# Router and last layer norm taken by groups into the attention loops, loop ends interleaved with the feed-forward work, scores and maxima reordered on TensorE

**Profiler page.** How to read it: one execution, slowest core, us unless ns; L and a number is a source line. 1 busy time by engine, 2 the same in 40 slices (tenths; PEclk the granted TensorE clock), 3 DMA queues, 4 the chain that set the end, 5 groups by cost and what they waited for, 6 DMA issues and landing times.

```text
span 559.2 us, 10233 instructions
## 1 busy us (share of the span) xinstructions
PE 472.5 (84%) x3829; PEld 362.1 (65%) x3829; DVE 282.4 (50%) x822; ACT 191.5 (34%) x376; POOL 181.0 (32%) x303
## 2 busy tenths in 40 slices
PE   1577899998826999989999999999289868897887
PEld 1343556555526888979999999998146545655466
DVE  3626666666453766162333323336856748563441
ACT  1343444444422544321122111222034545636621
POOL 8712202022004001064143133774510245645420
PEclk9989999999955899999999999999768979667789
DMA  8668753411000001010110103000341605100001
GB/s 246 155 221 268 160 154 91 127 42 28 2 1 1 0 2 39 1 38 2 39 39 0 38 0 77 1 1 18 96 128 36 147 19 145 30 14 2 1 21 56
DMA packets 37294, 34.70 MB, mean 62 GB/s; under 512 B 18177, under 2 KB 29057, under 8 KB 37249
## 3 DMA queue, kind: packets, MB, share of 16 engines
q1 hardware_dynamic: 35136, 33.05, 22.2%
q10 hardware_dynamic: 2112, 1.05, 0.7%
HBM read 20.85 MB, written 13.24 MB: 61 GB/s over the span
## 4 chain that ended last, share of the span: by engine, by line
PE 71%; DVE 13%; ACT 5%; issue 4%; DMA 3%; POOL 3%; SPq 1%; DVEq 0%; ACTq 0%; POOLq 0%
PE bank L1387 20%; PE bank L1274 7%; PE bank L1226 6%; PE bank L1381 5%; PE bank L1383 5%; PE bank L1382 5%; PE bank L1244 3%; ACT pT L648 3%; PE bank L1250 3%; DVE negmax L892 3%; PE bank L1257 3%; PE bank L1225 3%; PE bank L1301 2%; PE bank L1491 2%; DMA ctxT<-in_ctxT 1%
## 5 line engine op out<-in xcount | busy, mean ns | idle before, releaser
L1387 PEld LDWEIGHTS bank<-w2b,hid 128*128 128x128 f32 x1024 | 119.8, 192 | 2.7 <-issue 0.5
L1387 PE MATMUL bank<-w2b,hid 128*128 128x128 f32 x1024 | 121.0, 276 | 0.0
L892 DVE TENSOR_REDUCE negmax<-bank 128x4 fp32r<-128x480 f32 x128 | 83.6, 657 | 63.8 <-PE bank L1226 62.8
L1226 PE MATMUL bank<-kd,qs 128*128 128x480 f32 x128 | 71.3, 561 | 6.0 <-DVE negmax L892 3.6
L648 ACT ACTIVATE pT<-bank 120x512 f32<-120x512 f32 x128 | 67.0, 600 | 26.7 <-PE bank L1250 17.8
L730 ACT ACTIVATE hid<-bank 128x512 f32<-128x512 f32 x48 | 28.7, 598 | 112.7 <-PE bank L1383 110.9
L1381 PE MATMUL bank<-xh,w1h 128*128 128x512 f32 x128 | 54.4, 425 | 1.5 <-DVE hid L1058 1.5
L1274 PE MATMUL bank<-pT,vb 120*18 120x128 f32 x1024 | 46.6, 306 | 9.5 <-ACT pT L648 9.1
L551 POOL TENSOR_TENSOR x_all<-x_all,ytmp 128x512 f32<-128x512 f32 x24 | 30.9, 1289 | 73.3 <-DVE ytmp L1064 67.4
L468 POOL COPY vb<-vals 120x128 f32<-120x128 f32 x32 | 9.4, 297 | 139.1 <-PE bank L1274 130.4
L1383 PE MATMUL bank<-xh,w1l 128*128 128x512 f32 x128 | 51.3, 400 | 0.0
(11 more groups left out here) (201 smaller groups left out, 700.9 us busy)
## 6 DMA issues: line engine op xcount, KB each, us to landing
qs<-qx SPq DMA_DIRECT2D x32, 192.0 KB
kd<-kx SPq DMA_DIRECT2D x128, 45.0 KB
qx<-qh SPq DMA_DIRECT2D x16, 256.0 KB, 3.0
kx<-hid SPq DMA_DIRECT2D x3, 720.0 KB, 6.6
qx<-ql SPq DMA_DIRECT2D x8, 256.0 KB, 3.7
w1b<-in_w SPq DMA_DIRECT2D x8, 256.0 KB, 2.6
w2b<-in_w SPq DMA_DIRECT2D x8, 256.0 KB, 3.1
kx<-yo_all SPq DMA_DIRECT2D x2, 960.0 KB, 8.9
```

What stands on the lines that cost most here:

```text
L892: V.tensor_reduce(negmax[:, g, :, MAXROW], SQ[(5 * b + g) % 2][:, 0:J * S2].rearrange("p (j k) -> p j k", j=J), X, ALU.max, negate=True).t ...
L1226: T.matmul(dst, qs[b // TT % 2][:, g, b % TT, :], kd[b % 3][:, g, :, :].rearrange("p j k -> p (j k)"), start=(l == 1), stop=True).then_inc ...
L1387: last = T.matmul(bank[s % 2][:, b * D:(b + 1) * D], hid[s % 2][:, k, b * P:(b + 1) * P], w2b[s // TG][:, k, :], start=(k == 0), stop=(k = ...
```

**Timings so far.**

- times of 3 runs: 563.00, 555.39, 561.75 us; median 561.75
- profiled execution: 560.94 us, span 559.2 us, mean granted TensorE clock 0.904
- PE busy: 472.5 us (84%)
- PEld busy: 362.1 us (65%)
- DVE busy: 282.4 us (50%)
- ACT busy: 191.5 us (34%)
- POOL busy: 181.0 us (32%)

**Computes.**

```
x: 16 tiles of 128 x 128;  ctx: 16 tiles of 120 x 128
x = x + attention0(layernorm(x), ctx)          16 heads of 8, integer mask, biases
x = x + experts(layernorm(x))                  router: softmax(x @ Wr), best 2 of 8, capacity 640 a expert;
                                               h = relu(x @ W1[e]) @ W2[e], 128 -> 512 -> 128, times its gate
x = x + attention1(layernorm(x), ctx)          values and output layer-normed with gain and bias
x = x + gelu(layernorm(x) @ w1 + b1) @ w2 + b2 128 -> 512 -> 128
```

**Modification.** In the first attention GpSimd now computes the reciprocal deviation of groups 0 to 2 inside the loop (pooled_rstd, some 17 chained small operations), ScalarE normalises them, TensorE turns groups 0 and 1 and takes their logits, and GpSimd splits them into high and low parts. The two last turns of both loops are unrolled into a tail in which the four `up` steps of the next layer's first group stand between the last attention steps. Groups 2 and 3 of the router are turned and taken during expert stages 0 and 1; the gates are counted from stage 2 on. The values' deviations move from VectorE and ScalarE to GpSimd. In the second attention the statistics of a group of the last layer norm are taken by GpSimd together with the next group of the output norm, only group 0 is turned inside the loop, and the third group's statistics are taken by VectorE with the last output norm; the turns of the last two groups stand inside `down`. Queries of a group are normalised one turn earlier. In both loops scores 1 stand ahead of the output projection, and three of the four max_rows matmuls move from the start of the next turn to behind scores 3 of this one. The store of the second layer's keys waits two turns.

```diff
@@ -184,7 +184,7 @@
 
         N_LD_V, N_LD_K, N_LD_W, N_LD_F = 2, 4, 7, 8
         N_POOL_CONST = 25
-        IN_LOOP = (0, 2)
+        IN_LOOP = (2, 1)
         KEYS, CHUNK = B * S2, TT * S2
         V_BANKS = (0, 2, 3, 4, 5, 6, 7, 0)
         K1_BANKS = (2, 3, 4, 5)
...
@@ -205,8 +205,8 @@
 
         def tiles_turned_at(l, i):
 
-            n = (i - 8 - 3 * l) // 4
-            return n if (i - 8 - 3 * l) % 4 == 0 and 0 <= n < IN_LOOP[l] else None
+            n = (i - 8 - 5 * l) // 4
+            return n if (i - 8 - 5 * l) % 4 == 0 and 0 <= n < IN_LOOP[l] else None
 
         def tiles_turned_before(l, i):
 
...
@@ -317,13 +317,14 @@
                 store_queries(0)
                 spread_queries(0)
                 if l == 0:
-                    sp.wait_ge(k_low[1], TG)
-                    store_keys(1, 0, KEYS)
                     sp.wait_ge(k_stored[0], 96)
                 for i in range(-1, B - 3):
                     if i >= 0:
                         spread_keys(i + 3)
                     if l == 0 and i == 1:
+                        sp.wait_ge(k_low[1], TG)
+                        store_keys(1, 0, KEYS)
+                    if l == 0 and i == 2:
                         late_loads()
                     if l == 0 and i in (3, 5):
                         load_expert((i - 3) // 2, (i - 3) // 2)
...
@@ -434,8 +438,11 @@
                                             ALU.add, ALU.mult).then_inc(a["q_tile"], 1)
 
             def output_rstd(n):
+
                 pool.wait_ge(at[1]["out_stat"], TT * n + TT)
-                pooled_rstd(4, st_all, slice(TT * n, TT * n + TT), y_rstd)
+                if n:
+                    pool.wait_ge(x_stat, TT * n)
+                pooled_rstd(4, st_all, slice(TT * max(n - 1, 0), TT * n + TT), y_rstd)
 
             def output_added(n):
                 group = slice(TT * n, TT * n + TT)
...
@@ -444,16 +451,12 @@
                 pool.wait_ge(x_biased, TG + n + 1)
                 nc.gpsimd.tensor_tensor(x_all[:, group, :], x_all[:, group, :], yo_all[:, group, :], ALU.add).then_inc(x_updated, 1)
 
-            def tiles_rstd(n):
-                pool.wait_ge(x_stat, TT * n + TT)
-                pooled_rstd(5, st_all, slice(TT * n, TT * n + TT), ln[1]["rstd"])
-
             def last_bias(n):
                 group = slice(TT * n, TT * n + TT)
-                if n < TG - 1:
+                if n < 2:
                     pool.wait_ge(ln[1]["tile"], n + 1)
                 else:
-                    pool.wait_ge(ln[1]["last_tile"], 1)
+                    pool.wait_ge(ln[1]["last_tile"], n - 1)
                 nc.gpsimd.tensor_tensor(x_all[:, group, :], x_all[:, group, :], wide(b2_b[:, :], [P, TT, D], 1), ALU.add).then_inc(f_bias, 1)
 
             def attention(l):
...
@@ -484,29 +487,39 @@
                 bias(0)
                 bias(1)
                 for i in range(B - 2):
-                    if group_turned_at(i + 1) is not None:
-                        queries(l, group_turned_at(i + 1))
-                        bias(group_turned_at(i + 1))
+                    if group_turned_at(i + 2) is not None:
+                        queries(l, group_turned_at(i + 2))
                     values(i + 2)
+                    if i in (1, 5):
+                        bias(2 + i // 5)
                     if l == 0 and i in (9, 11):
                         split_expert(0, (i - 9) // 2)
                     if l == 1 and group_after(i + 2, 6) is not None:
                         output_rstd(group_after(i + 2, 6))
                     if l == 1 and group_after(i + 2, 8) is not None:
                         output_added(group_after(i + 2, 8))
-                    if l == 1 and group_after(i + 2, 9) is not None:
-                        tiles_rstd(group_after(i + 2, 9))
-                    if l == 1 and group_after(i + 2, 11) is not None:
-                        last_bias(group_after(i + 2, 11))
-
-            attention(0)
-
-            for tg in range(TG):
+                    if l == 1 and group_after(i + 2, 13) is not None:
+                        last_bias(group_after(i + 2, 13))
+                    if l == 0 and group_after(i + 2, 6) is not None:
+                        n = group_after(i + 2, 6)
+                        pool.wait_ge(a["out_stat"], TT * n + TT)
+                        pooled_rstd(2, st_all, slice(TT * n, TT * n + TT), ln[0]["rstd"])
+                    if l == 0 and group_after(i + 2, 10) is not None:
+                        split_tiles(group_after(i + 2, 10))
+
+            def split_tiles(tg):
                 group = slice(tg * TT * P, (tg + 1) * TT * P)
                 pool.wait_ge(ln[0]["T_ready"], tg + 1)
                 nc.gpsimd.tensor_copy(xh[:, group], xnT_all[:, group]).then_inc(x_round, 1)
                 pool.wait_ge(x_round, tg + 1)
                 nc.gpsimd.tensor_tensor(xl[:, group], xnT_all[:, group], xh[:, group].bitcast(F32), ALU.subtract).then_inc(x_split, 1)
+
+            attention(0)
+            power(0, slice(B - TT, B))
+            split_tiles(2)
+            split_tiles(3)
+            pool.wait_ge(v_stat, B)
+            pooled_rstd(1, st_v, slice(0, B), v_rstd)
 
             def normalised_values(n, part):
 
...
@@ -565,9 +578,9 @@
             attention(1)
 
             output_added(2)
-            tiles_rstd(2)
-            power(0, slice(B - TT, B))
-            power(1, slice(B - TT, B))
+            power(1, slice(B - 2 * TT, B))
+            last_bias(1)
+            power(2, slice(B - TT, B))
             last_bias(2)
             last_bias(3)
 
...
@@ -675,14 +694,10 @@
                         n = group_after(i, 7)
                         act.wait_ge(y_rstd, n + 1)
                         normalised_group(yo_all[:, TT * n:TT * n + TT, :], yo_all, 4, n).then_inc(y_norm, 1)
-                    if l == 1 and i < B + 1 and group_after(i, 10) is not None:
-                        normalised_tiles(1, group_after(i, 10))
-
-            def turned_all(l):
-                s = ln[l]
-                for tg in range(TG):
-                    act.wait_ge(s["turned"], tg + 1)
-                    nc.scalar.copy(xnT_all[:, tg * TT * P:(tg + 1) * TT * P], bank[2 * l + tg % 2][:, :]).then_inc(s["T_ready"], 1)
+                    if l == 1 and group_after(i, 12) is not None:
+                        normalised_tiles(1, group_after(i, 12))
+                    if l == 0 and group_after(i, 7) is not None:
+                        normalised_tiles(0, group_after(i, 7))
 
             act.wait_ge(ld_k, 16 * N_LD_K)
             act.wait_ge(c_pool, 1)
...
@@ -719,6 +728,13 @@
                 for k in range(KT):
                     act.wait_ge(m_up[k], s + 1)
                     nc.scalar.activation(hid[s % 2][:, k, :], bank[4 + k][:, :], ACT.Relu).then_inc(m_relu[k], 1)
+                    if s == 0 and k == 0:
+                        oT_copies[0](B - 1)
+                    if s == 2 and k == 1:
+                        act.wait_ge(r_logit, 1)
+                        nc.scalar.activation(pr[:, :, :], ra[:, :, :], ACT.Exp).then_inc(r_exp, 1)
+                if s < 2:
+                    turned_tiles(0, 2 + s, bank[2])
                 if s:
                     keep(s - 1)
             keep(2 * TG - 1)
...
@@ -930,11 +949,13 @@
                         norm_o(i - 2)
                     if there(i - 3):
                         tile_stat(i - 3)
-                    if l == 1 and group_after(i, 9) is not None:
-                        n = group_after(i, 9)
+                    if l == 1 and group_after(i, 10) is not None:
+                        n = group_after(i, 10)
                         dve.wait_ge(x_updated, n + 1)
                         for b in range(TT * n, TT * n + TT):
                             V.bn_stats(st_all[:, b, :], x_all[:, b, :]).then_inc(x_stat, 1)
+                    if l == 0 and i < B and group_after(i, 10) is not None:
+                        kept_logits(group_after(i, 10), bank[0])
                     if l == 0 and there(i):
                         V.bn_stats(st_v[0:S2, i, :], vals[0:S2, i, 1, :]).then_inc(v_stat, 1)
                     if there(i):
...
@@ -951,36 +972,18 @@
                         residual(i - 2)
                 dve.wait_ge(a["out_stat"], B)
 
-            def tiles(l, n):
-
-                s = ln[l]
-
-                def logits(tg):
-                    dve.wait_ge(s["logits"], tg + 1)
-                    V.tensor_copy(lg[:, tg * TT:(tg + 1) * TT, :], bank[2 + tg % 2][:, 0:TT * E].rearrange("p (b e) -> p b e", b=TT)).then_inc(s["logits_sb"], 1)
-
-                for tg in range(TG):
-                    if tg > 1:
-                        dve.wait_ge(s["turned"], tg - 1)
-                    for b in range(TT):
-                        last = normalised(xs[tg % 2][:, b, :], x_all, n, tg * TT + b)
-                    last.then_inc(s["tile"], 1)
-                    if l == 0 and tg:
-                        logits(tg - 1)
-                if l == 0:
```

(197 more changed lines are left out.)

15 lines of the change are left out of this document (5 added, 10 removed).

**Predicted.** The prediction took TensorE to bound the attention loops and experts, and a chain of small operations the stretches between and the end. Gains of 20 + 6 + 8 + 6 = 40 us gave 522 us, range 508 to 537.

**After the run.** Run time went down by 5.6%.

The changed kernel takes 527.13 us (median of 4 runs, 525.95 to 532.66), the kernel before 559.53 (4 runs): a ratio of 0.9443, 95% interval 0.9342 to 0.9544. The profiled execution has a span of 526.4 us, against 559.2 before. A profile is one execution: of the changed kernel with TensorE's old order, whose profiled execution took 548.3 us against a median of 534.4, only the first loop is read.

The account below looks back on a forecast made before the run.

Parts of the forecast that it names:

- the largest term: Between first attention's last values product and first expert matmul: 28 us of little TensorE work go; 20 us net gain.
- the step that was named: Second attention: earlier queries, fewer deviations on GpSimd and the reordering cut TensorE's idle 6.7 of 28 us; 8 us gain.
- The stalls: Estimated 4 us coming back: at the last group's turn, the late first gate count and four counts in stage 7.
- The step that failed: First attention loop: three max_rows matmuls fill a 0.53 us wait, some 0.4 us per turn; 6 us gain.
- its case for a slower kernel: Deviations on GpSimd and normalisations on ScalarE delay both loops, over 1.5 us a turn; 570 us, chance of slower 0.01.
- The end: 6 us forecast: At the kernel's end, freeing GpSimd saves about 2.5 us, moving most of a `down` ahead about 3.5; 6 us.

**Why the prediction was right, and where a step of it failed.**

Forecast were 522 us (508 to 537) and a gain of 40 us; measured were 527.13 us and, in the profiled executions, 32.8 us less. The direction and the largest term held; the gain was about a fifth smaller. The sum came closer than its smaller terms, partly by luck: 6.9 us missing in the first attention's loop and 3.2 at the end were offset in part by 4.0 more than forecast in the second attention's loop, which came from the granted clock as much as from the step that was named.

**Main cause: the serial stretch between the first attention and the experts.** Before, 28.1 us lay between the last values product and the first expert matmul, in which VectorE, with ScalarE's square roots, worked out the deviations of the values and of 16 tiles and normalised the tiles, and TensorE worked in short bursts at a clock of 0.55. After, it is 1.0 us. From the last transposed scores to the end of the first pair of experts the gain is 20.6 us; 20 were forecast. The stalls were forecast at 4 us and were about 2 (0.85 at the last group's turn, 1.2 at the gates). With the three first router groups put back behind the loop and all else kept, the stretch is 10.2 us, 15.0 us of the 20.6 remain, and the kernel runs at 0.959 of the time before instead of 0.944. Most of this gain is therefore a shorter chain, not work hidden in the loop.

**The step that failed: 6 us from the first loop.** The forecast saw TensorE wait 0.53 us for the last maximum in a steady turn, filled this wait with three matmuls, and took 0.4 us a turn as gain over the whole loop. The wait came 11 times in the loop of the kernel before, 5.7 us in all. Plain turns, those without queries, a projection or router work, did fall from 6.44 to 6.12 us. But the loop went from 98.1 to 99.0 us, so the term was missed by 6.9 us, for two reasons. First, the order is worth only part of it. With the three router groups behind the loop, the loop took 95.8 us, 2.35 less than before: TensorE waited 3.4 us less for the maxima, but 1.4 us more for ScalarE's exponentials, and turns with a projection grew from 7.3 to 7.6 us. Second, the router's turns, logits, normalisations and deviations cost the loop 3.2 us, from 95.8 to 99.0, mostly in the two turns of 7.8 and 7.2 us in which a group is transposed. The forecast counted none of this against the loop; delays by GpSimd and ScalarE stood only in its case for a slower kernel. With the router's work in the loop the order was worth less still: the changed kernel with the old order took 99.9 us there, 0.9 more.

**Second loop: 8 us forecast, 12.0 measured, the mechanism half right.** Half of it is one turn in which TensorE stood waiting 4.2 us for queries that GpSimd normalised behind a chain of 19 small operations, and ran at the lower clock behind the wait: 12.0 us before, 6.0 after. The other 6 us are three turns that ran at the lower clock before (7.5, 8.6 and 8.0 us) and nearly all at the higher one after (5.1, 7.2 and 5.9). Plain turns at full clock take 5.1 us in both orders, so the reordering, which the forecast credited here too, shows nothing. Earlier queries alone on the kernel before bring the long turn from 12.0 to 5.6 us and gain 1% (ratio 0.984 to 0.997). Queries one turn later in the changed kernel cost it more: two executions of 547.1 and 544.1 us are 0.97 of the kernel before instead of 0.944, and between the profiled executions it is 19.0 us, 4.5 in the first loop and 16.1 in the second. The first part is a wait of its own, since the router's chain in GpSimd's order makes late queries hurt in the first loop as well (a turn of 11.3 us instead of 7.2); of the second part 5.8 us are the long turn and 11.1 the five turns behind it, at the lower clock.

**The end: 6 us forecast, 2.8 measured.** VectorE's power (a step of the deviation that GpSimd computes for it) no longer waits for GpSimd (3.4 us before, 0.1 after), but the time from the last output copy to the turn of the last group stayed: 18.0 us before, 18.3 after. The saving went back into work newly on the same chain: four more statistics operations of the third group (0.85 us), a power over two groups (1.67 us instead of 1.01), a first VectorE step behind it of 1.16 us instead of 0.17, and the third group's normalisation (1.1 us). From that turn to the end it is 15.7 instead of 19.9 us, by the `down` now ahead of it; 3.5 were forecast for this and 4.2 came. Ahead of the last output copy, where the four `up` steps now stand, the way from the last transposed scores grew from 10.9 to 12.1 us. With these steps behind both tails instead, the way to the end is as long (46.1 us): putting them between was worth nothing at the end and 0.5 us behind the first attention.

**What stays open.** Why a stretch of the second loop falls to the lower clock. With the four first `up` steps behind both tails the kernel took 0.961 of the time before instead of 0.944, and in its profiled execution the second loop took 5.2 us more in turns whose code had not changed. TensorE did the same in both kernels for the 8 us before (busy 6.5 us at full clock, one wait of 1.5 us for exponentials); then the clock stayed at 0.50 for 20 us in one and at 1.00 in the other. In the changed kernel with its queries normalised one turn later TensorE ran at 0.50 for 36 us while busy 34. The Trainium skill, page "TensorE: Matmul & The Clock Gate", section "Part 1: The HAM clock gate (the "warmup" mystery)", says that the default state is throttled and activity releases the throttle. The fall at the long waits for queries in these traces (4.2 us in the kernel before, 3.5 us with the later queries) agrees with it; the 36 us at the lower clock in which TensorE was busy 34 do not, and where the same wait of 1.5 us was followed by a fall in one kernel and not in another, no run shows what made the difference.

**What to carry to other kernels.**

Fill a wait on one engine only after asking which wait stands next behind it: here removing 3.4 us of waiting for one engine brought 1.4 us of waiting for another. Count the turns that have the wait at all, and charge work that moves into a loop to that loop. A serial stretch between two stages is worth first shortening (take other work off its chain, start the next stage on the first group), which kept 15.0 of 20.6 us here. Only then spread it into the loop ahead: that brought 5.6 us more and cost the loop 3.2. On an in-order engine that serves a tight loop, place what TensorE needs next ahead of long chains of small operations.

**What the runs showed of the hardware.**

The price of a pause can exceed the pause: in the changed kernel with its queries normalised one turn later, a turn of 11.7 us was followed by five turns that together took 40.3 us, against 29.3 for the same five without the pause. The granted clock was 0.54 over 42 us there, and 0.96 over 42 us of the kernel without the pause; 0.50 is the level of 1.2 GHz and 1.00 that of 2.4 GHz. The price varies: in the kernel before, a turn of 12.0 us with a wait of 4.2 us was followed by turns of 6.2, 5.4 and 5.1 us.

A fall of the clock also came without such a pause, in turns whose code is the same in both kernels. This limits what a single profile can say: three kernels with the same code in the second loop took 88.2, 90.1 and 93.3 us there.
